# First layers and filter products from fp16 heads and tails, with the second layer and the next stages' first blocks moved later

## What was changed

The fp32 first layers of stages 1 to 4 and the filter products become three fp16 matmuls each, from a scaled head and tail of the weight (made once in the first sweep) and of the chunk's sum (head by ScalarE, tail by VectorE, in the memory of `z`). VectorE takes the scales off the first layer's result before ScalarE's leaky ReLU; in the filter products the row scales are folded into `filt` beforehand. The second layer follows two products behind the first, the third and the tail of the chunk one product later than before, and the orders of sweeps are changed to match. The number of products is the same.

```diff
 def triangle(s):
...
     if s == 1:
         a, b = ends(5, [2, 3, 4]), begins(2)
-        order += begins(0) + begins(1) + [v for n in range(3) for v in (a[n], b[n])]
+        order += a[:1] + begins(0) + a[1:2] + begins(1) + b[:1] + a[2:] + b[1:]
...
-        late = STAGES[s] == "uv_norm"
-        order += a[:late] + b[:1] + a[late:1] + b[1:2] + a[1:2 + late] + b[2:4] + a[2 + late:3] + b[4:5] + a[3:4] + b[5:] + a[4:]
+        if STAGES[s] == "uv_norm":
+            order += a[:2] + b[:1] + a[2:3] + b[1:3] + a[3:4] + b[3:5] + a[4:] + b[5:]
+        else:
+            order += b[:1] + a[:1] + b[1:2] + a[1:2] + b[2:4] + a[2:3] + b[4:5] + a[3:4] + b[5:] + a[4:]
+    elif STAGES[s] in MLP:
+        a, b = ends(5, range(5)), begins(2)
+        order += a[:1] + begins(0) + a[1:2] + begins(1) + a[2:3] + b[:1] + a[3:4] + b[1:2] + a[4:] + b[2:]
...
 def tail_step(kind):
-    return {"uv": 4, "vu": 4, "uv_norm": 6, "conv1": 4, "conv2": 4}.get(kind, 2)
+    return {"uv": 5, "vu": 5, "uv_norm": 7, "conv1": 4, "conv2": 4}.get(kind, 2)
...
+            def z_head(f):                                    # ScalarE
+                s, i = f // CHUNKS, chunk_of(f)
+                act.wait_ge(s_zscale, nth(SCALED, s, 0) // CHUNKS)
+                act.wait_ge(s_evict, evictions(N0 + min(START[f] + 1, NPROD)))
+                z_free(act, f)
+                nc.scalar.activation(z_pair[:, 0, :], y_part[:, i, :], ACT.Copy,
+                                     scale=z_scale[:, 0:1]).then_inc(s_zhead, 1)
...
+            def z_scales(s):                                  # VectorE, once for a stage
...
+                nc.vector.tensor_reduce(largest_undo[:, :], x_undo[:, s % 2, :], axis=AX.X,
+                                        op=ALU.max).then_inc(s_largest, 1)
+                dve.wait_ge(s_largest, k)
+                nc.vector.tensor_scalar(z_undo[:, :], largest_undo[:, :], 2.0 ** 15, None, ALU.mult).then_inc(s_zundo, 1)
+                dve.wait_ge(s_zundo, k)
+                nc.vector.tensor_scalar(z_scale[:, :].bitcast(i32), z_undo[:, :].bitcast(i32), -1.0, MIRROR,
+                                        ALU.mult, ALU.add).then_inc(s_zscale, 1)
+                nc.vector.tensor_tensor(lin_undo[:, :], z_undo[:, :], mat_undo[:, b:b + 1], ALU.mult).then_inc(s_linundo, 1)
+
+            def z_tail(f):
+                s, i = f // CHUNKS, chunk_of(f)
+                dve.wait_ge(s_zscale, nth(SCALED, s, 0) // CHUNKS)
+                dve.wait_ge(s_zhead, nth(SCALED, s, f % CHUNKS) - CHUNKS)
+                nc.vector.scalar_tensor_tensor(z_pair[:, 1, :], y_part[:, i, :], z_scale[:, 0:1], z_pair[:, 0, :],
+                                               ALU.mult, ALU.subtract).then_inc(s_z, 1)
+
+            def rowed(f):
...
+                dve.wait_ge(s_mm1, k)
+                dve.wait_ge(s_mm2, k - 1)
+                nc.vector.scalar_tensor_tensor(h1[:, :], m0[:, :], lin_undo[:, 0:1], undo_row[:, i, :],
+                                               ALU.mult, ALU.mult).then_inc(s_rowed, 1)
...
             def layer1(f):                                    # TensorE
...
+                nc.tensor.matmul(m0[:, :], mat_pair[:, a, 0, :], z_pair[:, 0, :], start=True, stop=False)
+                nc.tensor.matmul(m0[:, :], mat_pair[:, a, 0, :], z_pair[:, 1, :], start=False, stop=False)
+                nc.tensor.matmul(m0[:, :], mat_pair[:, a, 1, :], z_pair[:, 0, :], start=False,
+                                 stop=True).then_inc(s_mm1, 1)
...
             def linear(f):
...
-                        last = nc.tensor.matmul(to, z_j, m("L3_W1" if kind == "filter1" else "L3_W2"),
-                                                start=True, stop=True)
+                        nc.tensor.matmul(to, head, mat_pair[:, a, 0, :], start=True, stop=False)
+                        nc.tensor.matmul(to, head, mat_pair[:, a, 1, :], start=False, stop=False)
+                        last = nc.tensor.matmul(to, tail, mat_pair[:, a, 0, :], start=False, stop=True)
...
                         if at == 1:
                             layer1(f)
-                        if at == 2:
+                        if at == 3:
                             layer2(f)
-                        if at == 3:
+                        if at == 4:
                             layer3(f)
```

More of the change, by code:

```diff
@@ L43 @@
 COLS = ["uv_b1", "uv_b2", "vu_b1", "vu_b2"]
+PAIRED = ["vu_W1", "uv_W1", "L3_W1", "L3_W2"]
+SCALED = ("uv", "vu", "uv_norm", "filter1", "filter2")
 ROWVECS = ["uv_b3", "vu_b3", "L1_b", "L2_b"]
@@ L295, in build @@
         row_exp = sb("row_exp", [P, 1], f32)
-        row_undo = sb("row_undo", [P, ROWS], f32)
+        row_undo = sb("row_undo", [P, TILES], f32)
+        mat_pair = sb("mat_pair", [P, len(PAIRED), 2, FEAT], f16)
+        part_mat_max = sb("part_mat_max", [P, len(MATS)], f32)
+        mat_max = sb("mat_max", [P, len(MATS)], f32)
+        mat_exp = sb("mat_exp", [P, len(MATS)], f32)
+        mat_undo = sb("mat_undo", [P, len(MATS)], f32)
+        mat_scale = sb("mat_scale", [P, len(MATS)], f32)
+        largest_undo = sb("largest_undo", [P, 1], f32)
+        z_undo = sb("z_undo", [P, 1], f32)
+        z_scale = sb("z_scale", [P, 1], f32)
+        lin_undo = sb("lin_undo", [P, 1], f32)
         row_scale = sb("row_scale", [P, ROWS], f32)
@@ L309, in build @@
         z = sb("z", [P, CHUNK], f32)
+        z_pair = z[:, :].bitcast(f16).rearrange("p (a n) -> p a n", a=2)
         h1 = sb("h1", [P, CHUNK], f32)
@@ L358, in build @@
         s_evict = sem("bank_added")
+        s_pmatmax = sem("part_matrix_max_ready")
+        s_matmax = sem("matrix_max_ready")
+        s_matexp = sem("matrix_exponent_ready")
+        s_matundo = sem("matrix_undo_ready")
+        s_matscale = sem("matrix_scale_ready")
+        s_mathead = sem("matrix_heads_ready")
+        s_mattail = sem("matrix_pairs_ready")
+        s_largest = sem("largest_undo_ready")
+        s_zundo = sem("z_undo_ready")
+        s_zscale = sem("z_scale_ready")
+        s_linundo = sem("linear_undo_ready")
+        s_zhead = sem("z_head_ready")
+        s_rowed = sem("layer1_rows_unscaled")
         s_zalpha = sem("alpha_z_ready")
@@ L446, in evictions, with z_free @@
             return whole + max(0, n - N0)
+        def z_free(eng, f):
+            if f and kind_of(f - 1) in MLP:
+                eng.wait_ge(s_mm1, nth(MLP, (f - 1) // CHUNKS, (f - 1) % CHUNKS))
+            elif f:
+                eng.wait_ge(s_lin, f)
         def x_of(s, i):
@@ L539, in _ @@
                 reduce_max(f + 2)
+                if f == 0:
+                    pool.wait_ge(s_pmatmax, 1)
+                    nc.gpsimd.partition_all_reduce(mat_max[:, :], part_mat_max[:, :], P, AMAX).then_inc(s_matmax, 1)
                 if STAGES[s] == "conv2":
@@ L580, in diagonal @@
                 nc.scalar.activation(diag[:, j, :], ident[:, :], ACT.Copy,
-                                     scale=row_undo[:, j:j + 1]).then_inc(s_diag, 1)
+                                     scale=row_undo[:, t:t + 1]).then_inc(s_diag, 1)
             def heads(t, q):
@@ L602, in before_in_ring, with matrix_heads @@
                 return CHUNKS * t0 + q0 + 1
+            def matrix_heads():
+                act.wait_ge(s_matscale, 1)
+                for a, name in enumerate(PAIRED):
+                    b = MATS.index(name)
+                    last = nc.scalar.activation(mat_pair[:, a, 0, :], m(name), ACT.Copy, scale=mat_scale[:, b:b + 1])
+                last.then_inc(s_mathead, 1)
+            def z_head(f):
[5 more added lines that the diff above has]
+                                     scale=z_scale[:, 0:1]).then_inc(s_zhead, 1)
             def layer1(f):
@@ L606, in layer1 @@
                 k = nth(MLP, s, f % CHUNKS)
+                if f >= CHUNKS:
+                    act.wait_ge(s_rowed, k - CHUNKS)
+                    nc.scalar.activation(h1[:, :], h1[:, :], ACT.Prelu, bias=column(STAGES[s][:2] + "_b1"),
+                                         alpha=SLOPE).then_inc(s_h1, 1)
+                    return
                 act.wait_ge(s_mm1, k)
@@ L685, in _ @@
                         x_head(i - 1)
+                    if (t, q) == (2 * ROWS + 1, 3):
+                        matrix_heads()
                     if (j, q) == (3, 5):
@@ L691, in _ @@
                 for f, at in finishing(n):
+                    if at == 0 and kind_of(f) in SCALED and f >= CHUNKS:
+                        z_head(f)
+                for f, at in finishing(n):
                     kind = kind_of(f)
@@ L701, in _ @@
                         x_transposed(f)
-                    if kind in NORM and at == (4 if kind == "uv_norm" else 2):
+                    if kind in NORM and at == (5 if kind == "uv_norm" else 2):
                         deviation(f)
@@ L726, in row_scales @@
                     dve.wait_ge(s_ascaled, t - ROWS + 1)
-                power_of_two(row_mean[:, :], TOP - SHRINK, row_exp[:, :], row_undo[:, j:j + 1], row_scale[:, j:j + 1],
```

(86 more changed lines are left out.)

## The program it belongs to

```python
u = x                                    # stage 0..4: uv vu uv vu uv_norm
for _ in range(3):
    v = mlp(adj @ u, uv_W1, uv_b1, uv_W2, uv_b2, uv_W3, uv_b3)
    u = mlp(adj @ v, vu_W1, ...)         # the last u is not used
x = layernorm(x + v)
h = inv_deg * (a * adj + (1 - a) * I) @ x            # conv1
x = layernorm(x + relu(h @ W.T + b))
x = layernorm(x + x @ Wself.T + (adj @ x) @ Wneigh.T + b)   # conv2
s = f1[:, None] * (adj @ (x @ W1))                   # filter1
h = relu(adj @ s)                                    # relu
s = f2[:, None] * (adj @ (h @ W2))                   # filter2
x = layernorm(x + adj @ s)                           # out
# mlp: three times leaky_relu(x @ W + b)
```

## The kernel as it stood

| what | value |
|---|---|
| time, median of 3 runs | 2151.18 us (2149.84 to 2151.59) |
| time of the profiled execution | 2150.93 us |
| its span | 2149.1 us |
| TensorE matmul busy | 2115.0 us (98%) |
| VectorE busy | 1160.5 us (54%) |
| ScalarE busy | 480.7 us (22%) |
| granted TensorE clock, mean | 0.997 of full |
| chain that ended last | TensorE 93%, VectorE 4%, ScalarE 2% |

### One profiled run, no edit

How to read it: one execution, slowest core, us unless ns; L and a number is a source line. 1 busy time by engine, 2 the same in 40 slices (tenths; PEclk the granted TensorE clock), 3 DMA queues, 4 the chain that set the end, 5 groups by cost and what they waited for, 6 DMA issues and landing times.

```text
span 2149.1 us, 33759 instructions
## 1 busy us (share of the span) xinstructions
PE 2115.0 (98%) x13556; PEld 1193.2 (56%) x13556; DVE 1160.5 (54%) x2412; ACT 480.7 (22%) x874; POOL 47.6 (2%) x114
## 2 busy tenths in 40 slices
PE   6999999999999999999999999999999999999998
PEld 5889999944445444444444444554454444444444
DVE  7898888744335334433753764574353353343356
ACT  7988877511002101100210100010000000000000
POOL 0000000000000000000000000000000000000000
PEclk9999999999999999999999999999999999999999
DMA  9999999746653663665366356466637636746793
GB/s 353 385 367 340 334 309 301 260 194 219 240 210 118 244 249 142 211 246 201 139 244 250 114 216 252 162 219 258 242 118 269 262 135 225 266 170 231 257 368 129
DMA packets 114169, 507.58 MB, mean 236 GB/s; under 512 B 12768, under 2 KB 18272, under 8 KB 70112
## 3 DMA queue, kind: packets, MB, share of 16 engines
q1 hardware_dynamic: 112096, 499.14, 64.0%
q0 software_dynamic: 1920, 6.29, 0.9%
HBM read 434.08 MB, written 71.30 MB: 235 GB/s over the span
## 4 chain that ended last, share of the span: by engine, by line
PE 93%; DVE 4%; ACT 2%; issue 1%; POOL 0%; DVEq 0%; POOLq 0%; ACTq 0%
PE bank L1015 27%; PE bank L1016 27%; PE bank L1017 27%; PE bank L1026 4%; PE bank L1111 2%; PE bank L1089 2%; PE bank L1096 2%; PE bank L1144 1%; ACT ysum L563 1%; DVE blocks L733 0%; ACT blocks L595 0%; DVE y_part L773 0%; DVE blocks L739 0%; PE bank L1142 0%; PE bank L1140 0%
## 5 line engine op out<-in xcount | busy, mean ns | idle before, releaser
L1015 PE MATMUL bank<-blocks,x_parts 128*128 128x512 f16 (+1 forms) x3836 | 1182.0, 323 | 10.3 <-DVE blocks L739 7.7
L1016 PE MATMUL bank<-blocks,x_parts 128*128 128x512 f16 (+1 forms) x3836 | 1182.0, 323 | 0.0
L1017 PE MATMUL bank<-blocks,x_parts 128*128 128x512 f16 (+1 forms) x3836 | 1181.3, 323 | 0.0
L773 DVE SCALAR_TENSOR_TENSOR y_part<-bank,x_undo,y_part 128x512 f32<-128x512 f32 x545 | 408.4, 749 | 714.8 <-PE bank L1017 714.5
L1015 PEld LDWEIGHTS bank<-blocks,x_parts 128*128 128x128 f16 x3836 | 376.4, 98 | 303.7 <-issue 16.7
L1016 PEld LDWEIGHTS bank<-blocks,x_parts 128*128 128x128 f16 x3836 | 376.3, 98 | 298.2 <-issue 21.9
L1017 PEld LDWEIGHTS bank<-blocks,x_parts 128*128 128x128 f16 x3836 | 376.4, 98 | 292.2
L649 ACT ACTIVATE x_parts<-x_f,x_scale 128x512 f16<-128x512 f32 x80 | 57.8, 722 | 647.7 <-DVE x_scale L716 647.7
L739 DVE TENSOR_TENSOR blocks<-bank,blocks 128x512 f16<-128x512 f32 x256 | 172.1, 686 | 39.1 <-ACT blocks L595 37.1
L1026 PE MATMUL bank<-ident,blocks 128*128 128x128 f32 x1024 | 158.6, 279 | 15.2 <-DVE blocks L733 15.2
L595 ACT ACTIVATE blocks<-bank 128x512 f16<-128x512 f32 x256 | 149.9, 596 | 58.0 <-PE bank L1026 54.5
(11 more groups left out here) (86 smaller groups left out, 777.5 us busy)
## 6 DMA issues: line engine op xcount, KB each, us to landing
blocks<-adjT SPq DMA_DIRECT2D x343, 1024.0 KB, 4.8
blocks<-adj SPq DMA_DIRECT2D x128, 512.0 KB, 6.3
adjT<-blocks SPq DMA_DIRECT2D x256, 256.0 KB, 5.7
x_f<-x POOLq DMA_DIRECT2D x16, 256.0 KB, 5.2
x<-x_f POOLq DMA_DIRECT2D x8, 256.0 KB, 4.0
result<-x_f SPq DMA_DIRECT2D x8, 256.0 KB, 4.7
mat<-mats SPq DMA_DIRECT2D x1, 704.0 KB, 13.0
vec<-rowvecs SPq DMA_DIRECT2D x1, 256.0 KB, 5.9
```

The costliest lines, as they stand in the source:

```text
L773: nc.vector.scalar_tensor_tensor(y_part[:, i, :], src, x_undo[:, s % 2, c:c + 1], y_part[:, i, :], ALU.mult, ALU.add).then_inc(s_evict, 1)
L1015: nc.tensor.matmul(to, x_parts[:, s % 2, k, 0, :], head, start=start, stop=False)
L1016: nc.tensor.matmul(to, x_parts[:, s % 2, k, 0, :], tail, start=False, stop=False)
L1017: return nc.tensor.matmul(to, x_parts[:, s % 2, k, 1, :], head, start=False, stop=stop)
```

## Expected

TensorE was taken to bound the kernel where the change acts, after the first pass over the matrix. 2151.2 - 10.3 (gain) + 10.8 (load waits) + 7 (late inputs) = about 2158 us, range 2147 to 2166.

## Measured

Slower: a run takes 0.56% more time than it did.

The changed kernel takes 2162.48 us (median of 4 runs, 2160.92 to 2166.57) against 2150.51 us for the kernel before on the same chip: the ratio is 1.0056, with a 95% interval of 1.0044 to 1.0068. It is 12.0 us slower.

What follows compares the result with a forecast made beforehand.

Steps and rivals of the forecast that it cites:

- best case: Whole kernel: loads land before TensorE reaches their products and pairs are just in time; the 10.3 us stay, 2142 us.
- upper bound of 9 us for late inputs: Layer inputs: 0.1 us for 18 lone chunks, 0.6 for six first chunks, 0.5 for eight filter chunks; +9 at most.
- The gain of 10.3 us by fp16 matmuls: TensorE: three fp16 matmuls per fp32 first layer save 6.8 us over 32 chunks, filter products 3.5 over 16 chunks.
- The waits for loads: Second sweep's (5,3), (1,1), (5,4) wait 5.0, 3.4, 1.5 us for slots given up late; uv_norm sweep 0.9; +10.8.
- Late inputs of layers: Layer inputs: eviction, ScalarE head and VectorE tail have the pair at 2.9 when TensorE wants it at 2.8; 7 us counted.
- The later second layer hides the row scaling: First layers: the added row scaling is hidden by the later second layer, so no time was put for it.
- the sum's premise that a wait costs its own length: TensorE, after the first pass over the matrix: what its queue gains or waits for goes one to one into the end.

## Review

### Why the prediction was right, and where it was off

The main cause: the new order of the second sweep makes three products use blocks whose loads could not start earlier. All 14 slots are full there. Two of the three loads go into a slot that the product directly ahead gives up, one into a slot given up one product earlier, and a load needs 4.8 us. TensorE waits 5.0, 3.5 and 1.5 us there, with 0.9 more in the uv_norm sweep, and loses another 3.1 us by running at half clock behind the first two waits: 14.0 us, against a loss of 12.0 in all. With that one order rewritten, so that two or more products lie between, and all else of the change kept, the kernel took 2150.35 us against 2151.19 before; with the new orders and steps alone and fp32 layers it took 2164.21 us against the same 2151.19.

Slower was forecast, at 2158 us in a range of 2147 to 2166; it is 2162.5. (The forecast's terms add up to 2158.7 us; its best case, all of the gain and no wait, is 2140.9 and not 2142; its upper bound of 9 us for late inputs adds up to 9.4. None of this changes the account.) Step by step:

- *The gain of 10.3 us by fp16 matmuls.* Right. The first layer went from 0.86 to 0.65 us, the filter product from 0.89 to 0.68: about 10 us.
- *The waits for loads, estimated at 5.0, 3.4, 1.5 and 0.9 us.* Right, in place and in size: 5.00, 3.50, 1.54 and 0.87. They came out of counting slots: which product gives up the slot that a load goes to, how many products and layers lie between that one and the load's reader, against the landing time in the page's table of loads. The trace before showed no wait for a load, so only the count could show that the new order had used up the distance. Counted over all loads in the kernels' own plans, at least two products lay between before; after, none, none and one in the second sweep and one in the uv_norm sweep, and two or more everywhere else.
- *Late inputs of layers, 7 us.* An input now passes ScalarE (head) and VectorE (tail) behind the eviction of its bank, one operation more than before. Right in kind, mis-sized in parts: 5.6 us. The first chunk of each of six stages loses 0.47 us where 0.6 was put, and 16 others lose 0.07 to 0.08 each, where 0.1 was put for 18. Eight filter chunks that follow each other closely lose 0.19 each where 0.5 was put: the fp16 tail of the features of the chunk ahead, also on VectorE, delays the eviction by only 0.13 us (it starts at 1579.29, and 0.42 us after the last matmul would have been 1579.16). That the first chunk's extra comes from the scales is shown: with these computed one product earlier, 0.47 became 0.08 at all six stages, and the kernel took 2159.89 us.
- *The later second layer hides the row scaling.* Right: no wait of TensorE for it shows, before or behind the second layer.
- *The step that failed was the sum's premise that a wait costs its own length.* The waits of 5.0 and 3.5 us were each followed by matmuls at half pace, 3.1 us that no term held.
- *The first sweep was left out.* Making the weights' heads and tails there costs VectorE, among others, a reduction of 1.6 us and tails of 1.1 us, and TensorE 1.9 us. The traces show it: between the same two layers lie 363.0 us in all three kernels that make them, and 361.1 in the kernel before and in the one with the new orders alone, which do not. A run without only this part was not made.

The last two terms, 5.0 us, less the 1.4 us by which the input term was too large, are most of the 4.5 us between forecast and time.

Where did the arithmetic's 10 us go, once the order of the second sweep is mended? Late inputs (5.6), the first sweep (1.9) and the uv_norm wait (0.9) take 8.4 of it back. The kernel with the mended order is 0.8 us below before (ratio 0.9996, 0.9987 to 1.0005), which can't be told from no change.

### What to carry to other kernels

When an order of work over a fixed set of buffers is changed, list for each load which piece of work gives up its buffer and how much work lies between that and the reader; below one landing time (4.8 us here, about two products) the engine waits, however idle the queue is. A trace that shows no such wait says nothing of how near the order is to one. On an engine that bounds the kernel, price a wait of some microseconds at more than its length. Count the gain of a shorter matmul only after pricing what must now be made for it: here an input that took one operation more, over two engines, arrived up to 0.5 us late.

### What the hardware showed that was not expected

In the changed kernel, TensorE waited 5.2 and 3.7 us from start to start. Behind these waits the granted clock was 0.58 and 0.57 of full, as a mean over 4 us, and fp16 matmuls with 512 columns started 0.43 us apart in place of 0.216, the pace of 1.2 GHz against that of 2.4. The Trainium skill, page "TensorE: Matmul & The Clock Gate", section "Wait — 56ns, not 53.3ns?", gives 426.7 and 215.7 ns for these two states; the trace agrees.

The fall depends on more than the length of the wait. In the changed kernel the second wait, 3.34 us idle, was followed by it. In the kernel with the scales computed earlier, the first wait was followed by a mean clock of 0.50 over 5 us, which cost about 2.8 us, and the second, 3.37 us idle, by no fall at all (window, length, busy time and count of TensorE's matmuls, its weight loads, VectorE, ScalarE and GpSimd, the granted clock, the share of DMA and GB/s):

```profile
488.00:493.00 5.00, 4.99 (x12) 1.96 (x13) 0.00 (x0) 0.00 (x0) 0.00 (x0) 0.50 0.00 0
...
502.00:506.00 4.00, 4.00 (x19) 1.80 (x20) 1.12 (x4) 0.05 (x1) 0.00 (x0) 1.00 0.12 16
```

The waits of 1.4 us and less were followed by full clock in every trace. So a wait of 3 to 5 us cost between nothing and 2.8 us more here, and a single run does not say which.
